# VectorE subtracts the whole rest of a unit, and row statistics read two tiles alternately

## The diff under test

VectorE subtracts all four tiles of a unit in one instruction, reading PSUM and `g_hi`; the subtracting matmuls, the negated identity and ScalarE's copy of the rest go. The layout of `g_hi`, `g_lo` and of the transposes in PSUM goes from (chunk, tile) to (tile, chunk). The statistics of two tiles are taken by one `bn_stats` whose input steps through the two tiles alternately, so that its figures for even and odd elements belong to one tile each; there is no `bn_aggr`. The third figure of each is 256 times the variance, so GpSimd adds 256 times epsilon, and the weights carry a factor 16. GpSimd's add and power are done once for two units.

```diff
-SETUP_STEPS = 4 + 5 + 4 * CB + 4
-def vector_tiles(m):
-    return 1 + m % 2
+ROOT = 16.0
+SETUP_STEPS = 3 + 5 + 4 * CB + 4
+DT = 4
...
-        st = sb("st", [P, UNITS, UT, 6])
-        mv = sb("mv", [P, UNITS, UT, 2])
+        st = sb("st", [P, UNITS, UT, 3])
...
-        g_hi = sb("g_hi", [P, GR, CB, UT * P], F32R)
-        g_lo = sb("g_lo", [P, GR, CB, UT * P], F32R)
+        g_hi = sb("g_hi", [P, GR, UT, CB, P], F32R)
+        g_lo = sb("g_lo", [P, GR, UT, CB, P], F32R)
...
 GpSimd:
-                if live(3):
+                if live(3) and (j - 3) % 2 == 1:
                     n, u = k * UNITS + j - 3, (j - 3) % UNITS
-                    pool.wait_ge(f_mv, n + 1)
-                    nc.gpsimd.tensor_tensor(ve[:, u], mv[:, u, :, 1], eps_t[:, 0:UT], ALU.add).then_inc(f_ve, 1)
+                    pair = slice(u - 1, u + 1)
+                    pool.wait_ge(f_bn, n + 1)
+                    nc.gpsimd.tensor_tensor(ve[:, pair], st[:, pair, :, 2],
+                                            eps_sum[:].rearrange("p (u t) -> p u t", t=UT),
+                                            ALU.add).then_inc(f_ve, 2)
                     pool.wait_ge(f_ve, n + 1)
-                    nc.gpsimd.tensor_tensor(rstd[:, u], ve[:, u], exponent[:, 0:UT],
-                                            ALU.pow).then_inc(f_rs, 1)
+                    nc.gpsimd.tensor_tensor(rstd[:, pair], ve[:, pair],
+                                            exponent[:].rearrange("p (u t) -> p u t", t=UT),
+                                            ALU.pow).then_inc(f_rs, 2)
...
 TensorE:
-                    pe.wait_ge(f_lc, m0 + m + 1)
...
-                                                g[:, r, c, t * P:(t + 1) * P], w[:, c], start=(n == 0),
+                                                g[:, r, t, c], w[:, c], start=(n == 0),
...
                     freed(pe, f_lo, m0 + m - 1)
-                    freed(pe, f_lc, m0 + m - 1)
-                    for c in range(CB):
-                        for t in range(UT):
-                            last = nc.tensor.matmul(ps[:, q + c, t * P:(t + 1) * P],
+                    for t in range(UT):
+                        for c in range(CB):
+                            col = (t % 2 * CB + c) * P
+                            last = nc.tensor.matmul(ps[:, q + t // 2, col:col + P],
...
-                if live(2):
-                    m = j - 2
-                    q, r, own = (m % 2) * 2, m % GR, vector_tiles(m) * P
-                    pe.wait_ge(f_hi, m0 + m + 1)
-                    for c in range(CB):
-                        last = nc.tensor.matmul(ps[:, q + c, own:UT * P], neg_ident[:],
-                                                g_hi[:, r, c, own:UT * P], start=False, stop=True,
-                                                skip_group_check=True)
-                    last.then_inc(f_sub, 1)
...
 ScalarE:
-                if live(3):
-                    m = j - 3
-                    q, r, own = (m % 2) * 2, m % GR, vector_tiles(m) * P
-                    act.wait_ge(f_sub, m0 + m + 1)
-                    nc.scalar.activation(g_lo[:, r, :, own:UT * P], ps[:, q:q + 2, own:UT * P],
-                                         ACT.Copy).then_inc(f_lc, 1)
...
 VectorE:
-                last = V.tensor_scalar(w_s[:, k], w_t[:, k], lnw[:, k:k + 1], GAIN, ALU.mult, ALU.mult)
+                last = V.tensor_scalar(w_s[:, k], w_t[:, k], lnw[:, k:k + 1], GAIN * ROOT, ALU.mult, ALU.mult)
...
             def rest(m0, m):
-                q, r, own = (m % 2) * 2, m % GR, vector_tiles(m) * P
-                dve.wait_ge(f_lc, m0 + m + 1)
+                q, r = (m % 2) * 2, m % GR
+                dve.wait_ge(f_hi, m0 + m + 1)
                 freed(dve, f_mm, m0 + m - GR + 1)
-                V.tensor_tensor(g_lo[:, r, :, 0:own], ps[:, q:q + 2, 0:own], g_hi[:, r, :, 0:own].bitcast(F32),
+                V.tensor_tensor(g_lo[:, r, 0:DT].rearrange("p t c n -> p (t c n)"),
+                                ps[:, q:q + 2].rearrange("p b n -> p (b n)")[:, 0:DT * C],
+                                g_hi[:, r, 0:DT].bitcast(F32).rearrange("p t c n -> p (t c n)"),
                                 ALU.subtract).then_inc(f_lo, 1)
             def stats(m0, m):
...
-                for t in range(UT):
-                    last = V.bn_stats(st[:, u, t], state[:, u, t * C:(t + 1) * C])
+                for t in range(0, UT, 2):
+                    last = V.bn_stats(st[:, u, t:t + 2].rearrange("p a b -> p (a b)"),
+                                      state[:, u, t * C:(t + 2) * C].rearrange("p (t c) -> p c t", t=2))
                 last.then_inc(f_bn, 1)
-            def aggregate(m0, m):
-                u = m % UNITS
-                dve.wait_ge(f_bn, m0 + m + 1)
-                dve.sem_inc(passed["dve"], 1)
-                for t in range(UT):
-                    last = V.bn_aggr(mv[:, u, t], st[:, u, t])
-                last.then_inc(f_mv, 1)
```

More of the change, by code:

```diff
@@ L80, in build @@
         ident = sb("ident", [P, P])
-        neg_ident = sb("neg_ident", [P, P], F32R)
         avg = sb("avg", [P, P])
@@ L84, in build @@
         eps_t = sb("eps_t", [P, 8])
+        eps_sum = sb("eps_sum", [P, 8])
         gain_t = sb("gain_t", [P, 8])
@@ L211, in build @@
         f_bn = sem("f_bn")
-        f_mv = sem("f_meanvar")
         f_ve = sem("f_ve")
@@ L221, in build @@
         f_hi = sem("g_hi_ready")
-        f_sub = sem("g_hi_subtracted")
-        f_lc = sem("g_lo_copied")
         f_mm = sem("product_done")
@@ L309, in _ @@
             nc.gpsimd.memset(avg[:], 1.0 / C).then_inc(s_id, 1)
-            pool.wait_ge(s_id, 11)
+            nc.gpsimd.memset(eps_sum[:], EPS * C).then_inc(s_id, 1)
+            pool.wait_ge(s_id, 12)
             def slot(k, j, live):
@@ L382, in _ @@
         def _(pe):
-            pe.wait_ge(s_id, 11)
+            pe.wait_ge(s_id, 12)
             pe.wait_ge(s_in, 7 * 16)
@@ L389, in _ @@
             last.then_inc(s_wt, 1)
-            pe.wait_ge(s_set, 4)
+            pe.wait_ge(s_set, 3)
             for k in range(CB):
@@ L497, in slot @@
                     freed(pe, f_lo, m0 + m - 1)
-                    freed(pe, f_lc, m0 + m - 1)
-                    for c in range(CB):
-                        for t in range(UT):
-                            last = nc.tensor.matmul(ps[:, q + c, t * P:(t + 1) * P],
+                    for t in range(UT):
+                        for c in range(CB):
+                            col = (t % 2 * CB + c) * P
+                            last = nc.tensor.matmul(ps[:, q + t // 2, col:col + P],
                                                     state[:, m % UNITS, t * C + c * P:t * C + (c + 1) * P],
-                                                    ident[:], start=(t == 0), stop=True, is_transpose=True,
-                                                    skip_group_check=True)
+                                                    ident[:], start=(t % 2 + c == 0), stop=True,
+                                                    is_transpose=True, skip_group_check=True)
                     last.then_inc(f_tp, 1)
@@ L588, in slot @@
                     freed(act, f_mm, m0 + m - GR + 1)
-                    nc.scalar.activation(g_hi[:, r], ps[:, q:q + 2], ACT.Copy).then_inc(f_hi, 1)
+                    nc.scalar.activation(g_hi[:, r], ps[:, q:q + 2].rearrange("p b (t c n) -> p (b t) c n", t=2, c=CB),
+                                         ACT.Copy).then_inc(f_hi, 1)
                 if live(2):
@@ L626, in _ @@
             for k in range(CB):
-                last = V.tensor_scalar(w_s[:, k], w_t[:, k], lnw[:, k:k + 1], GAIN, ALU.mult, ALU.mult)
+                last = V.tensor_scalar(w_s[:, k], w_t[:, k], lnw[:, k:k + 1], GAIN * ROOT, ALU.mult, ALU.mult)
             step(last)
-            dve.wait_ge(s_id, 11)
-            step(V.tensor_scalar(neg_ident[:], ident[:], -1.0, None, ALU.mult))
+            dve.wait_ge(s_id, 12)
             for k in range(CB):
@@ L824, in _ @@
                     rest(0, m)
-                aggregate(0, m)
             for b in range(BATCHES):
@@ L848, in step_of_all @@
                             rest(k * UNITS, u + 2)
-                        if not (isinstance(k, int) and k * UNITS + u + 3 >= SLOTS):
-                            aggregate(k * UNITS, u + 3)
                 first = b * STEPS
```

## The computation

```python
def step(h, _):
    h = h + 0.01 * jnp.tanh(h)
    h = h * jax.nn.sigmoid(h)
    h = _layernorm(h, ln_w, ln_b)          # mean, variance, rsqrt(var + 1e-5)
    h = jnp.einsum('bsc,dc->bsd', h, W) + b
    return (h, None)
x, _ = jax.lax.scan(step, x, None, length=30)
x = x + _L0_gnn_ref(_layernorm(x), adj, W, a)      # first part
x = x + _L0_ffn_ref(_layernorm(x), ln_w, ln_b, W, b)  # second part, with the steps
```

## The kernel as it stood

| | value |
|---|---|
| time, median of 3 runs | 4778.35 us (4778.12 to 4782.94) |
| span of the profiled execution | 4777.8 us |
| busy, share of the span | TensorE 96%, VectorE 93%, ScalarE 82%, GpSimd 83% |
| the first 700 us (graph part) | TensorE 88% busy, granted clock 0.93 |
| 900 to 1100 us (steady steps) | busy: TensorE 200.0 us, VectorE 185.1, ScalarE 175.1, GpSimd 180.0; granted clock 1.00 |
| TensorE matmuls in those 200 us | 1697, 34 to a unit: 4.01 us a unit |
| last step of a batch (VectorE, per unit) | 3.24 us `x_sb` (L840) and 1.38 us `state` (L777) are added to its usual work; VectorE has no gap |
| GpSimd's power | 0.71 us for 128x2 values, 1.02 us for 128x4 |
| GpSimd's add of the tanh | 2.42 us for 128x1024 |

### Profiler output for the unedited kernel

How to read it: one execution, slowest core, us unless ns; L and a number is a source line. 1 busy time by engine, 2 the same in 40 slices (tenths; PEclk the granted TensorE clock), 3 DMA queues, 4 the chain that set the end, 5 groups by cost and what they waited for, 6 DMA issues and landing times.

```text
span 4777.8 us, 115787 instructions
## 1 busy us (share of the span) xinstructions
PE 4574.0 (96%) x37260; PEld 4485.9 (94%) x37260; DVE 4440.7 (93%) x15224; ACT 3932.2 (82%) x5378; POOL 3975.2 (83%) x3663
## 2 busy tenths in 40 slices
PE   7889997999999989999999989999999899999998
PEld 6778886999999989999999989999999799999998
DVE  8999998999999999999999999999999999999999
ACT  5777776888888868888888868888888688888886
POOL 4767666988898878988898868998989688899886
PEclk9998997999999999999999999999999899999999
DMA  2222223000000001000000010000000000000000
GB/s 59 69 70 68 67 67 104 0 0 0 0 0 0 0 26 44 0 0 0 0 0 0 4 66 0 0 0 0 0 0 0 35 0 0 0 0 0 0 0 35
DMA packets 87706, 85.54 MB, mean 18 GB/s; under 512 B 4720, under 2 KB 87536, under 8 KB 87664
## 3 DMA queue, kind: packets, MB, share of 16 engines
q1 hardware_dynamic: 87664, 85.08, 5.7%
HBM read 51.51 MB, written 33.55 MB: 18 GB/s over the span
## 4 chain that ended last, share of the span: by engine, by line
PE 83%; DVE 11%; issue 5%; DVEq 0%; ACT 0%; POOL 0%; DMA 0%; SPq 0%; ACTq 0%; POOLq 0%
PE ps L485 56%; PE ps L502 18%; PE ps L515 6%; DVE x_sb L671 3%; DVE nmx L696 1%; PE ps L432 1%; DVE x_sb L840 1%; DVE x_st L732 1%; PE ps L467 1%; DVE g_st L741 1%; DVE mxl L691 1%; DVE state L811 1%; DVE hn L716 0%; DVE state L777 0%; DVE x_sb L693 0%
## 5 line engine op out<-in xcount | busy, mean ns | idle before, releaser
L376 POOL TENSOR_TENSOR state<-state,th 128x1024 f32<-128x1024 f32 x960 | 2320.6, 2417 | 9.6 <-ACT th L606 9.6
L485 PE MATMUL ps<-w_hi,g_hi 128*128 128x256 f32 x7680 | 2236.3, 291 | 1.4 <-DVE g_lo L786 1.4
L485 PE MATMUL ps<-w_lo,g_hi 128*128 128x256 f32 x7680 | 2154.9, 281 | 0.0
L485 PE MATMUL ps<-w_hi,g_lo 128*128 128x256 f32 x7680 | 2154.0, 280 | 0.0
L811 DVE SCALAR_TENSOR_TENSOR state<-ps,rstd,c_bc 128x256 f32<-128x256 f32 x3840 | 1591.2, 476 | 282.7 <-PE ps L485 282.7
L589 ACT ACTIVATE g_hi<-ps 128x1024 fp32r<-128x1024 f32 x960 | 987.3, 1028 | 583.0 <-PE ps L502 582.9
L485 PEld LDWEIGHTS ps<-w_lo,g_hi 128*128 128x128 f32 x7680 | 1456.4, 190 | 0.0
L485 PEld LDWEIGHTS ps<-w_hi,g_hi 128*128 128x128 f32 x7680 | 1453.1, 189 | 1.8 <-DVE g_lo L786 1.8
L485 PEld LDWEIGHTS ps<-w_hi,g_lo 128*128 128x128 f32 x7680 | 1449.1, 189 | 0.0
L794 DVE BATCH_NORM_STATS2 st<-state 128x6 f32<-128x256 f32 x3840 | 1339.3, 411 | 0.0
L502 PE MATMUL ps<-ident,state 128*128 128x128 f32 x7680 | 1007.2, 275 | 105.0 <-issue 65.6
(11 more groups left out here) (81 smaller groups left out, 3335.4 us busy)
## 6 DMA issues: line engine op xcount, KB each, us to landing
xin<-in_x SPq DMA_DIRECT2D x64, 256.0 KB, 2.8
xres<-in_x SPq DMA_DIRECT2D x64, 256.0 KB, 2.7
x_scratch<-xres SPq DMA_DIRECT2D x64, 256.0 KB, 2.2
x_sb<-x_scratch SPq DMA_DIRECT2D x32, 512.0 KB, 8.8
out<-x_sb SPq DMA_DIRECT2D x32, 512.0 KB, 2.9
gw<-in_L_gnn_W SPq DMA_DIRECT2D x1, 256.0 KB, 2.8
a_bc<-in_L_gnn_a SPq DMA_DIRECT2D x1, 256.0 KB, 4.4
adj_i<-in_adj SPq DMA_DIRECT2D x1, 256.0 KB, 4.6
```

What stands on the lines that cost most here:

```text
L376: nc.gpsimd.tensor_tensor(state[:, u], state[:, u], th[:, j % TR], ALU.add).then_inc(f_u, 1)
L485: last = nc.tensor.matmul(ps[:, q + t // 2, t % 2 * C:(t % 2 + 1) * C], g[:, r, c, t * P:(t + 1) * P], w[:, c], start=(n == 0), stop=(n == ...
```

## On the chip

Slower: a run takes 0.55% more time than it did.

| | before | changed |
|---|---|---|
| time, median of 4 runs each | 4780.4 us (4778.12 to 4782.94) | 4808.11 us (4804.73 to 4809.65) |
| span of the profiled execution | 4777.8 us | 4806.6 us |
| busy: TensorE, VectorE, ScalarE, GpSimd | 96, 93, 82, 83% | 92, 98, 70, 77% |

The ratio is 1.0055 (95% interval 1.0041 to 1.007): the change made the kernel slower by 28 us, where 56 us less had been forecast.

What follows compares the result with a forecast made beforehand. VectorE was to become the limit at 3.90 us, with TensorE's 3.71 plus a wait close by: period 3.94 us. 928 x (4.01 - 3.94) = 65 us gained, 9 us lost at batch ends, net about -56: 4722 us, range 4675 to 4785.

Steps and rivals of the forecast that it cites:

- TensorE held the kernel before, and the subtraction's removal leaves it 3.71 us a unit: Steady units: TensorE's gapless chain, period 4.01 us, loses about 0.29 us of subtraction, leaving 3.71 us.
- VectorE's unit goes from 3.64 to 3.90 us: VectorE, steady units: new state 1.58, statistics 1.19, rest 1.13, no aggregation; 3.90 us makes it the limit.
- The terms taken by slope: VectorE's longer reads: statistics at 0.33 plus 0.27 us each, 1.19 in all; rest 0.32 + 3 x 0.27 = 1.13 us.
- The wait of the transposes for the rest: TensorE, steady units: transposes wait for the rest two units back; refill and signal add an estimated 0.2 to 0.25 us.
- Batch ends lose 9 us: The 32 units of batch ends, held by VectorE, lose 0.27 us each, 9 us in all.
- The strongest other side: VectorE's statistics: 1 KB hops cost 0.6 ns more per element; unit 4.5 us, kernel about 5260 us; slower overall 0.28.
- ScalarE and GpSimd only lose work: Both engines lose work; a power over 8 values should stay below 2 us for two units, off the path.

Runs made afterwards that it cites:

- The statistics part alone: The kernel before with alternating reads, no `bn_aggr`, add and power for two units at once, the subtraction still split: 4766.86 us, 0.9973 of the kernel before.
- The subtraction part alone: The changed kernel with the old statistics (four reads of 256), aggregation, add and power per unit: one run, 5040.84 us.

## Review

### Why the prediction was wrong

The forecast was 4722 us (4675 to 4785), the result 4808 us.

**The main cause.** In the changed kernel neither engine is the limit by its own work. The limit is a loop through both, which comes round once in two units. VectorE ends the rest of unit u; 0.14 us later TensorE starts the transposes of unit u+2, which need the place in PSUM that unit u held; they take 1.06 us in the chain, and behind them, in program order, comes the product of unit u (2.84); 0.02 us later VectorE starts the new state of u, then takes the statistics of u+3, and only then forms the rest of u+2, which closes the loop. The first half is 0.14 + 1.06 + 2.84 + 0.02 = 4.06 us, the second, the new state to the end of the rest, 4.03 us (1006.55 to 1010.58). Together 8.09 us for two units, a mean of 4.05. These are the figures of one round of the chain; over the steady units the two halves average 4.04 and 4.02 us, and the measured period is 4.03 us, against 4.01 before. In every steady unit looked at (880) the transposes start 0.05 to 0.15 us after that rest has ended. What shows the loop to be the cause is the exchange of two steps: with the rest formed ahead of the statistics, the same instructions gave a period of 3.91 us and 4692.9 us in all, 0.981 of the kernel before (0.9794 to 0.9827). 4.03 - 3.91 = 0.12 us a unit, 928 times, is 111 of the 115 us between the two. About 0.03 of the 0.12 is VectorE's own unit, 3.94 us when unheld in the changed kernel and 3.91 in the exchanged order (why the order changes that wasn't shown); the remaining 0.09 us is waiting. A second run agrees: with statistics that read their 512 values in order, VectorE's unheld unit fell by 0.05 us to 3.89, but the period only by 0.03, to 4.00, as a loop over two units has it.

Point by point:

- *TensorE held the kernel before, and the subtraction's removal leaves it 3.71 us a unit.* Right within 0.02 us. With half of the statistics left out on VectorE, TensorE was busy in all of the 200 us from 900 to 1100 us, at a period of 3.725 us, and the kernel took 4508 us.
- *VectorE's unit goes from 3.64 to 3.90 us.* Right within 0.04 us: 3.94 us unheld in the changed order and 3.91 in the exchanged one, and 4.27 us with the old statistics and the whole subtraction. The terms taken by slope were good to 0.01 us for the rest (1.12 to 1.13 us, forecast 1.13) and to 0.05 us for the statistics (1.22 to 1.24 us, forecast 1.19).
- *The wait of the transposes for the rest adds an estimated 0.2 to 0.25 us to TensorE's slot, so the period is 3.94 us.* This is the step that failed. The wait had been seen; its size and its form were wrong. The size came from no row of the kernel before, in whose steady steps no transpose waits. It adds 0.14 us from the end of the rest to the first transpose, 0.19 us in front of and in the transposes, as they no longer overlap the product ahead of them, and 0.02 us to the new state: 0.35 us in all, a half-loop of 4.06. And it was held against VectorE's 3.90 us as one engine's slot against the other's, not as one half of a loop whose other half, up to the end of the rest, is 4.03 us. The period was 0.09 us longer than forecast, which is 84 us over 928 units, and that is nearly all of the 86 us by which the forecast missed.
- *Batch ends lose 9 us.* Right in sign, too large: 4.3 us. The first unit of each batch, which stands outside of the mean period, lost 2 to 3 us more in all. Another 5.1 us came before the first new state (813.3 us after the start against 808.2; 812.8 with the two steps exchanged); their cause stays open.
- *The strongest other side: a hop of 1 KB at every element makes VectorE's statistics 0.6 ns an element slower.* It did not come. Read in order, one instruction took 682 instead of 704 ns, so the hop cost 0.04 ns an element. The Trainium skill (Vector Engine (DVE) Microarchitecture Reference, "Measured stream behaviour on trn2", under "The SBUF access granule: adjacent pairs") reports such a price for two-source operations, and full rate for a one-source operation whose stream alternates between two regions 16 KiB apart; this case, one source and 1 KB, lies with the latter but for those 3%. The kernel became slower without it.
- *ScalarE and GpSimd only lose work.* True, and worth nothing: ScalarE went from 82 to 70% busy and GpSimd from 83 to 77%, both off the path. The power over 8 values took 1.65 us for two units, within the forecast bound of 2 us.

The two parts of the change do not add up, since each moves the limit elsewhere. The statistics part alone gave 4766.9 us (0.9973 of before; 0.9961 to 0.9984), as TensorE was still the limit. The subtraction part alone took 5040.8 us, as VectorE's unit grew to 4.27 us. Both together let the two engines' own units come close to each other, at most 3.73 us and 3.94, and there the waits between them decide.

### What to carry to other kernels

When work moves from the engine at the limit to another, and both then need nearly the same time, add up the loop between them: from the end of the one's result through the other's work and back, with each signal and each lost overlap, divided by the number of units that it spans. Where that is longer than either engine's own unit, it is the period. The order of steps within the second engine then counts as much as their length: what the other engine waits for comes first, what has slack comes last. Busy shares do not show such a loop (here 96 and 99%). What shows it is that both engines start right behind each other, TensorE 0.14 us after VectorE's rest and VectorE 0.02 us after TensorE's product; in the exchanged order the first still holds and the second does not (1.05 us), and the loop no longer decides. Uneven periods are no sign of it by themselves: the kernel before, with TensorE alone at its limit, had units of 3.98 and 4.06 us in turn (VectorE's new states started at 1723.15, 1727.13 and 1731.19 us), as its subtraction had two widths.

### What was not expected of the hardware

- A stream of matmuls that was interrupted paid for its start again. The same eight transposes stand in the chain with 0.87 us behind a running product, and with 1.06 us behind a wait (the ends of matmuls are modelled in the profile, so the 0.19 us are to be read with the product behind them, not as a length of their own). The Trainium skill (TensorE: Matmul & The Clock Gate, "Single matmul latency") gives a fixed part of about 166 ns for a single bf16 matmul at full clock; the transposes here are f32, and their 0.19 us are near it.
- One `bn_stats` over 512 values took 704 ns against two of 410 ns, and gave each of two tiles its own figures, which also saved 0.29 us of aggregation a unit. Read in order it took 682 ns, 22 ns less. But with the rest formed ahead of it the same alternating read took 686 ns from 1000 to 1200 us (693 over the whole span); what makes the difference stays open.
- GpSimd's power took 1.02 us for 4 values a row and 1.65 us for 8: two units at once cost GpSimd 0.2 us less a unit, besides one add in two.
